# The last two tiles of a fused mixture and low-rank FFN kernel: high halves in a row, choices before additions

### What is the reference?

```python
# agg_w, agg_b: per sample, from a small MLP on cond_128 and a softmax over 8 mixtures
y   = einsum('boi,bih->boh', agg_w, x) + agg_b[:, :, None]      # x: (128, 32, 512) f32
xf  = y.reshape(-1, 512)
p   = softmax(xf @ gate_W.T)                                     # 8 experts
weights, sel = top_k(p, 2); weights /= weights.sum()
h   = einsum('td,erd->ter', xf, A) * (w_dense[:, :, None] * 2.0) # rank 8 for each expert
out = x + xf @ W_base.T + einsum('ter,eor->to', h, B)
```

### What does the change do?

For the last two tiles (30 and 31) TensorE multiplies both high halves one after the other; tile 31 has its high half in bank 3 and its low half in bank 0, which the tiles otherwise use for other things. VectorE does choice, scaling and residual of tile 30, then of tile 31, and then the additions of tiles 29, 30 and 31. ScalarE computes the exponential for tile 31 before it copies the transposed products of tile 30. `lora`, `choose` and `finish` take their banks as arguments; in all other tiles they have the banks of before.

```diff
+        LAST_A, LAST_B = 0, 3
...
 @block.scalar
-            for k in range(SLOTS):
+            for k in range(SLOTS - 1):
                 step((GROUPS - 1) * SLOTS + k, k, False, k >= SLOTS - 2)
+            exp_gap(TILES - 1, SLOTS - 1)
+            copy_hsT(TILES - 2, SLOTS - 2)
             copy_hsT(TILES - 1, SLOTS - 1)
...
 @block.vector
-            for k in range(SLOTS):
-                step((GROUPS - 1) * SLOTS + k, k, GROUPS - 1, False, k >= SLOTS - 2, False)
-            finish(TILES - 1, SLOTS - 1, GROUPS - 1, False)
+            for k in range(SLOTS - 2):
+                step((GROUPS - 1) * SLOTS + k, k, GROUPS - 1, False, False, False)
+            choose(TILES - 2, SLOTS - 2, OB + SLOTS % 2)
+            scale(TILES - 2, SLOTS - 2)
+            residual(TILES - 2, SLOTS - 2, GROUPS - 1)
+            choose(TILES - 1, SLOTS - 1, LAST_B)
+            scale(TILES - 1, SLOTS - 1)
+            residual(TILES - 1, SLOTS - 1, GROUPS - 1)
+            finish(TILES - 3, SLOTS - 3, GROUPS - 1, False, OA + 1, OB + 1)
+            finish(TILES - 2, SLOTS - 2, GROUPS - 1, False, OA, OB)
+            finish(TILES - 1, SLOTS - 1, GROUPS - 1, False, LAST_A, LAST_B)
...
 @block.tensor
-            for k in range(SLOTS):
-                step((GROUPS - 1) * SLOTS + k, k, GROUPS - 1, False, k >= SLOTS - 2, False)
-            turn_hs(TILES - 1, SLOTS - 1)
-            lora(TILES - 1, SLOTS - 1)
+            for k in range(SLOTS - 2):
+                step((GROUPS - 1) * SLOTS + k, k, GROUPS - 1, False, False)
+
+            high, low = slice(HALF, WIDE), slice(0, HALF)
+            t, k = TILES - 2, SLOTS - 2
+            pe.wait_ge(yhi_ready, t + 1)
+            pe.wait_ge(half_ready, t - 1)
+            base(t, k, ps[:, OB, 0:HALF + GA], high).then_inc(ga_done, 1)
+            turn_hs(t - 1, k - 1)
+            pe.wait_ge(yhi_ready, t + 2)
+            base(t + 1, k + 1, ps[:, LAST_B, 0:HALF + GA], high).then_inc(ga_done, 1)
+            pe.wait_ge(out_ready, t - 1)
+            base(t, k, ps[:, OA, 0:HALF], low, range(2))
+            lora(t - 1, k - 1, OA + 1, OB + 1)
+            base(t, k, ps[:, OA, 0:HALF], low, range(2, 3))
+            turn_hs(t, k)
+            base(t + 1, k + 1, ps[:, LAST_A, 0:HALF], low, range(2))
+            lora(t, k, OA, OB)
+            base(t + 1, k + 1, ps[:, LAST_A, 0:HALF], low, range(2, 3))
+            turn_hs(t + 1, k + 1)
+            lora(t + 1, k + 1, LAST_A, LAST_B)
```

More of the change, by code:

```diff
@@ L328, in _, with exp_gap @@
             nc.scalar.activation(w_sum[:], ps[:, 3, :], ACT.Copy).then_inc(wsum_ready, 1)
+            def exp_gap(t, k):
+                act.wait_ge(gap_ready, t + 1)
+                nc.scalar.activation(gap_exp[:, k % 2], gap[:, k % 2], ACT.Exp).then_inc(gap_exp_ready, 1)
             def step(t, k, first, last):
@@ L332, in step @@
                     copy_hsT(t - 1, (k - 1) % SLOTS)
-                act.wait_ge(gap_ready, t + 1)
-                nc.scalar.activation(gap_exp[:, k % 2], gap[:, k % 2], ACT.Exp).then_inc(gap_exp_ready, 1)
+                exp_gap(t, k)
                 if not last:
@@ L421, in link, with choose @@
                 dve.wait_ge(gate_step, LINKS * t + n)
-            def choose(t, k):
-                bank, gp = OB + k % 2, k % 2
+            def choose(t, k, bank):
+                gp = k % 2
                 scalar = agg_b[:, bass.ds(t, 1)]
@@ L462, in scale, with finish @@
                 nc.vector.tensor_tensor(hs_parts[:, gp, 1], hs[:], hs_parts[:, gp, 0], ALU.subtract).then_inc(hs_ready, 1)
-            def finish(t, k, turn, peeled):
+            def finish(t, k, turn, peeled, bank_a, bank_b):
                 dve.wait_ge(lora_done, 2 * t + 1)
@@ L469, in finish @@
                     dve.wait_ge(stored[k], 16 * turn)
-                nc.vector.tensor_tensor(o_sb[:, k, HALF:D], ps[:, OB + k % 2, 0:HALF], xb[:, k, HALF:D],
+                nc.vector.tensor_tensor(o_sb[:, k, HALF:D], ps[:, bank_b, 0:HALF], xb[:, k, HALF:D],
                                         ALU.add).then_inc(half_ready, 1)
                 dve.wait_ge(lora_done, 2 * t + 2)
-                nc.vector.tensor_tensor(o_sb[:, k, 0:HALF], ps[:, OA + k % 2, 0:HALF], xb[:, k, 0:HALF],
+                nc.vector.tensor_tensor(o_sb[:, k, 0:HALF], ps[:, bank_a, 0:HALF], xb[:, k, 0:HALF],
                                         ALU.add).then_inc(out_ready, 1)
@@ L486, in step @@
             def step(t, k, turn, first, last, peeled):
-                choose(t, k)
+                choose(t, k, OB + k % 2)
                 residual(t, k, turn)
-                if last and k == SLOTS - 1:
-                    scale(t, k)
                 if not first:
                     back = 1 if k == 0 else 0
-                    finish(t - 1, (k - 1) % SLOTS, turn - back, peeled)
-                if not (last and k == SLOTS - 1):
-                    scale(t, k)
+                    b = (k - 1) % SLOTS
+                    finish(t - 1, b, turn - back, peeled, OA + b % 2, OB + b % 2)
+                scale(t, k)
                 if not last:
@@ L584, in base, with lora @@
                 return last
-            def lora(t, k):
+            def lora(t, k, bank_a, bank_b):
                 pe.wait_ge(hsT_ready, t + 1)
-                for bank, cols in ((OB, slice(HALF, D)), (OA, slice(0, HALF))):
-                    out = ps[:, bank + k % 2, 0:HALF]
+                for bank, cols in ((bank_b, slice(HALF, D)), (bank_a, slice(0, HALF))):
+                    out = ps[:, bank, 0:HALF]
                     nc.tensor.matmul(out, hsT[:, k % 2], bT_hi[:, cols], start=False, stop=False, skip_group_check=True)
@@ L620, in sums, with step @@
                 last.then_inc(wsum_ps, 1)
-            def step(t, k, turn, first, last, peeled):
+            def step(t, k, turn, first, peeled):
                 if first:
@@ L642, in step @@
                 out, cols = ps[:, OA + k % 2, 0:HALF], slice(0, HALF)
-                split = 1 if last else 2
-                base(t, k, out, cols, range(split))
+                base(t, k, out, cols, range(2))
                 if not first:
[L648 to L651, removed]
+                    lora(t - 1, (k - 1) % SLOTS, OA + (k - 1) % 2, OB + (k - 1) % 2)
+                base(t, k, out, cols, range(2, 3))
+                mix(t + 2, (k + 2) % SLOTS, turn + (1 if k >= SLOTS - 2 else 0))
             pe.wait_ge(agg_by_act, 2 * SPT)
@@ L658, in _ @@
             for k in range(SLOTS):
-                step(k, k, 0, k == 0, False, k < 2)
+                step(k, k, 0, k == 0, k < 2)
             with pe.Fori(1, GROUPS - 1) as g:
                 for k in range(SLOTS):
-                    step(g * SLOTS + k, k, g, False, False, False)
-            for k in range(SLOTS):
-                step((GROUPS - 1) * SLOTS + k, k, GROUPS - 1, False, k >= SLOTS - 2, False)
-            turn_hs(TILES - 1, SLOTS - 1)
-            lora(TILES - 1, SLOTS - 1)
+                    step(g * SLOTS + k, k, g, False, False)
+            for k in range(SLOTS - 2):
[18 more added lines that the diff above has]
+            lora(t + 1, k + 1, LAST_A, LAST_B)
 _INS = ["x", "cond_128", "L0_cond_W0", "L0_cond_b0", "L0_cond_W1", "L0_cond_b1", "L0_cond_W2", "L0_cond_b2",
```

### What does the profiler show before the change?

How to read it: one execution, slowest core, us unless ns; L and a number is a source line. 1 busy time by engine, 2 the same in 40 slices (tenths; PEclk the granted TensorE clock), 3 DMA queues, 4 the chain that set the end, 5 groups by cost and what they waited for, 6 DMA issues and landing times.

```text
span 178.6 us, 4011 instructions
## 1 busy us (share of the span) xinstructions
PE 166.6 (93%) x1237; PEld 163.0 (91%) x1237; DVE 150.4 (84%) x614; ACT 51.2 (29%) x139; POOL 5.9 (3%) x18
## 2 busy tenths in 40 slices
PE   2789978999999999999999999999999999999872
PEld 1678977999999999999999999999999999999861
DVE  6577969888888889888888888888888898888873
ACT  3568962222222212222211222222222122222110
POOL 7211000000000000000000000000000000000000
PEclk9999999999999999999999999999999999999997
DMA  2895002334333333223333333333323232331113
GB/s 62 195 218 132 0 4 61 117 117 123 117 111 108 94 114 108 101 96 98 117 117 117 117 117 117 117 117 117 110 102 90 109 117 100 93 114 47 59 62 117
DMA packets 15001, 18.55 MB, mean 104 GB/s; under 512 B 5672, under 2 KB 6312, under 8 KB 14992
## 3 DMA queue, kind: packets, MB, share of 16 engines
q1 hardware_dynamic: 14896, 18.45, 32.8%
q0 software_dynamic: 96, 0.00, 0.0%
HBM read 10.05 MB, written 8.39 MB: 103 GB/s over the span
## 4 chain that ended last, share of the span: by engine, by line
PE 82%; DVE 6%; ACT 5%; issue 2%; DMA 2%; SPq 1%; DVEq 0%; ACTq 0%
PE ps L582 54%; PE ps L571 16%; PE ps L592 4%; PE ps L593 4%; ACT agg_bd L294 3%; PE ps L598 2%; DMA mix_raw<-in_L_cond_weight_dram 2%; PE ps L551 1%; ACT w_copy L282 1%; ACT y_hi L310 1%; SPq L171 1%; PE ps L519 0%; DVE o_sb L470 0%; DVE ga L433 0%; DVE mix_parts L367 0%
## 5 line engine op out<-in xcount | busy, mean ns | idle before, releaser
L582 PE MATMUL ps<-wT_hi,y_hi 128*128 128x328 f32 (+1 forms) x256 | 50.6, 320 | 1.4 <-ACT agg_bd L294 1.0
L582 PE MATMUL ps<-wT_lo,y_hi 128*128 128x328 f32 (+1 forms) x256 | 44.9, 297 | 0.0
L582 PE MATMUL ps<-wT_hi,y_lo 128*128 128x328 f32 (+1 forms) x256 | 44.8, 297 | 0.0
L582 PEld LDWEIGHTS ps<-wT_hi,y_hi 128*128 128x128 f32 x256 | 37.0, 192 | 2.3 <-ACT agg_bd L294 1.2
L582 PEld LDWEIGHTS ps<-wT_lo,y_hi 128*128 128x128 f32 x256 | 38.0, 189 | 0.0
L582 PEld LDWEIGHTS ps<-wT_hi,y_lo 128*128 128x128 f32 x256 | 37.7, 188 | 0.0
L571 PE MATMUL ps<-agg_bd,x_sb 128*128 (+1 forms) x256 | 35.4, 284 | 0.4 <-ACT agg_bd L294 0.4
L571 PEld LDWEIGHTS ps<-agg_bd,x_sb 128*128 128x128 f32 x256 | 32.8, 200 | 0.6 <-ACT agg_bd L294 0.6
L310 ACT ACTIVATE y_hi<-ps 128x512 fp32r<-128x512 f32 x32 | 19.1, 597 | 43.8 <-PE ps L571 43.7
L444 DVE SCALAR_TENSOR_TENSOR xb<-w_sum,agg_b,x_sb 128x512 f32<-128x512 f32 x32 | 23.9, 746 | 0.0
L415 DVE TENSOR_TENSOR y_lo<-ps,y_hi 128x512 fp32r<-128x512 f32 x32 | 21.9, 684 | 1.8 <-ACT y_hi L310 1.8
(11 more groups left out here) (93 smaller groups left out, 135.0 us busy)
## 6 DMA issues: line engine op xcount, KB each, us to landing
x_sb<-in_x_dram SPq DMA_DIRECT2D x32, 256.0 KB, 2.7
out_dram<-o_sb SPq DMA_DIRECT2D x31, 256.0 KB, 2.1
w_nat<-in_L_ffn_W_base_dram SPq DMA_DIRECT2D x4, 256.0 KB, 4.0
out_dram<-o_sb SPq DMA_DIRECT2D x2, 128.0 KB, 1.8
w_sb<-in_L_cond_W_dram SPq DMA_DIRECT2D x2, 64.0 KB, 2.1
mix_raw<-in_L_cond_weight_dram SPq DMA_DIRECT2D x4, 32.0 KB
ga_nat<-in_L_ffn_A_dram SPq DMA_DIRECT2D x1, 128.0 KB
b_nat<-in_L_ffn_B_dram SPq DMA_DIRECT2D x4, 32.0 KB, 4.1
```

The source lines that it names most:

```text
L582: last = nc.tensor.matmul(out, y[:, k % 2, c], w[:, c, cols], start=(term == 0 and c == 0), stop=(term == 2 and c == C - 1))
```

### What were the times without the change?

| what | value |
| --- | --- |
| time, median of 3 runs | 180.55 us (180.45 to 181.14) |
| time of the profiled execution | 180.42 us |
| its span in the trace | 178.6 us |
| TensorE busy | 166.6 us (93%) |
| VectorE busy | 150.4 us (84%) |
| ScalarE busy | 51.2 us (29%) |
| chain that ended last, by engine | PE 82%, DVE 6%, ACT 5% |
| PE busy in 168 to 172 us / 172 to 175.5 us | 3.55 of 4.00 us / 2.01 of 3.50 us |
| DVE busy in the same stretches | 2.96 of 4.00 us / 2.70 of 3.50 us |

### What did the forecast say?

VectorE was taken to set the end: 1.43 us of waits go, less 0.2 us for the scaling, about 1.2 us gained, with little loss at the stores. Forecast 179.4 us, range 178.9 to 180.4.

### Did it help?

The edit saved 0.58% of the run time.

The changed kernel takes 179.51 us (median of 6 runs, 179.13 to 179.6) against 180.46 us before (6 runs, 180.22 to 181.14). The ratio is 0.9942, with a 95% interval of 0.9925 to 0.996. The profiled execution took 179.58 us, and its span is 177.8 us (178.6 before).

A forecast was written before the change was run, and what follows sets the result against it.

The forecast's parts named there:

- The second wait: VectorE's 0.63 us wait for the last low-rank product, claimed to go, hidden behind the additions of tiles 29 and 30.
- The sum on VectorE: Tile 30 to last addition: 1.43 us of waits less 0.2, about 1.2 us gained; last addition starts near 174.6.
- The scaling's price: Scaling must wait for the choice's last step, the residual no longer between: 0.1 us for each of two tiles.
- The stores: Stores of tiles 29, 30 and 31, asked for within about 1.4 us: little loss, at most a few tenths.
- The step that was too short: 786 KB of three stores take 2.2 us, fitting between first issue near 173.6 and an undisturbed last store's data end.
- the predicted side: Whole kernel faster by over 0.5%, chance 0.66; within 0.5% 0.26, slower by over 0.5% 0.08.
- The feared other side: At the end, three stores one behind the other at 2.1 us each: about 182.0 us; no chance of its own.

### Why was the prediction right, and where a term was mis-sized?

**What makes the kernel faster.** VectorE, which sets the end, no longer stands still for the high half of the last tile. In the trace before, it waited 0.80 us ahead of the choice for tile 31, because TensorE could write tile 31's high half only after the addition of tile 29's high half had emptied the bank. The prediction said that a spare bank would take this wait away. With a spare bank for that half alone, and VectorE's order as before, the wait was gone, the stretch of VectorE from the start of tile 30's choice to the start of the last addition fell from 9.47 to 8.58 us, and the kernel took 179.64 us against 180.71. The whole change took 179.60 us beside it. The spare bank, with the place in TensorE's order that it allows, is thus the main cause of the measured gain.

The two belong together. In the trace before, TensorE itself stood still for the bank for only 0.45 us:

```profile
168.92 0.84 PE L582 MATMUL ps<-wT_hi,y_hi 128*128 128x328 f32 x4 [0.45 <-DVE o_sb L470]
```

Until then it multiplied tile 30's low half, which stood ahead of tile 31's high half. With the spare bank alone TensorE multiplied tile 31's high half from 167.61 to 169.57 us, ahead of two thirds of that low half, and VectorE's stretch fell by 0.89 us. With the bank and TensorE's order of before, about 0.80 - 0.45 = 0.35 us of the wait would have stayed; that is an estimate, no run has it.

**The second wait.** The prediction said that 0.63 us ahead of the last additions, spent on the round trip of the last scaled products over TensorE and ScalarE, would be covered by other work of VectorE. They were: with only the last tile's residual moved behind its scaling, and the old banks, the wait was gone, the stretch fell to 8.92 us, and the kernel took 180.31 us against 180.71. With the whole change, where that wait is gone too, the stretch is 8.10 us.

**The sum on VectorE.** The prediction took 1.43 us of waits, less 0.2 us because the scaling must now wait for the last step of the choice, and so 1.2 us. The trace shows 1.37 us. The scaling's price was right: 0.20 us from the start of that step to the scaling, with 0.09 us to the residual before, so 0.11 us for each of two tiles. What was left out is that an instruction behind a wait also loses the overlap with the one ahead of it. Between the last step of tile 30's scaling and the choice for tile 31 there were 1.02 us from start to start before, of which 0.80 counted as idle; the residual now starts 0.14 us after that same step, so the gap shrank by 0.88 us and not by 0.80. Ahead of the last additions it was 1.04 us, and is 0.33: 0.71 us and not 0.63. 0.88 + 0.71 - 0.22 = 1.37 us. The lines of the kernel before:

```profile
169.97 0.23 DVE L462 TENSOR_TENSOR hs_parts<-hs,hs_parts 128x64 f32<-128x64 f32 x1
...
172.25 0.17 DVE L440 TENSOR_TENSOR chosen<-rest,ga 128x8 f32<-128x8 f32 x1
172.34 0.74 DVE L444 SCALAR_TENSOR_TENSOR xb<-w_sum,agg_b,x_sb 128x512 f32<-128x512 f32 x1
...
174.43 0.41 DVE L473 TENSOR_TENSOR o_sb<-ps,xb 128x256 f32<-128x256 f32 x1
```

On chained VectorE instructions, the Trainium skill, page VectorE: DVE Perf Modes, section Rules for kernel authors, advises to "Minimize op *count*, not sems". Where that is read as a wait costing nothing, this case's traces do not agree for instructions this short: behind the same 0.17 us instruction, the next one starts after 0.20 us with a wait on it and after 0.09 us without, and the measurement decides.

**The stores.** This is the term that was mis-sized. The prediction put the bunched stores of the last three tiles at "little loss, at most a few tenths", and its sum carried no amount for them. The traces show about 0.3 us: the span ends 3.11 us after the start of the last addition, in two traces, and 2.79 us before. Of this, 0.17 us is the issue (the last store is asked for 0.66 us after that start, with 0.49 before), and the rest lies behind the issue (2.45 and 2.30 us to the end).

The step that was too short is where the data begin. The prediction had the 786 KB of the three tiles go out in 2.2 us from the first issue on, and so end before the data of an undisturbed last store would. In the changed kernel the first of these stores was issued at 173.81 us; the second line below is the rate from 174 to 178 us, in 40 slices of 0.1 us.

```profile
173.81 0.33 SPq L192 DMA_DIRECT2D out_dram<-o_sb  x1
...
GB/s 0 0 0 0 0 0 164 389 451 369 369 348 348 349 430 389 389 369 369 369 338 307 348 328 359 338 358 297 93 0 0 0 0 0 0 0 0 0 0 0
```

The data began only at about 174.6 us, 0.8 us behind that issue, and went out without a gap until about 176.9: 2.3 us, about the time that the prediction gave them, but begun too late to fit. They end 2.2 us after the start of the last addition. In the kernel before, where the rate falls between the stores, they end 1.9 us after it; by that an undisturbed last store would have ended its data at 176.6 us here, 2.0 us after 174.6.

With tiles 29 and 30 not stored at all, the span ended 2.82 us after the start of the last addition, and VectorE's 8.11 us were unchanged; with the spare bank alone, where VectorE's last wait keeps the stores of tiles 30 and 31 apart, it was 2.83 us with or without those stores. So the time is given back to stores that VectorE's own speed has pushed together. To move the additions of tile 29 ahead of the choice for tile 31 did not help the time (179.60 us), since tiles 30 and 31 still followed each other at once; the end was 2.98 us there.

The Trainium skill, page DMA: Bandwidth & Descriptors, section Anatomy of one DMA, fits a transfer that GpSimd issues as about 2.0 us plus its bytes at 436 GB/s; for a half store of 131 KB that is an estimate of 2.3 us. The stores here are issued by SyncE and took less: in the trace with the last tile's store alone, a half store landed 1.8 us after its issue, and the span ended 177.6 - 175.34 = 2.26 us after the issue of the second half. The measurement decides.

**The time.** 179.4 us was predicted and 179.51 measured, within the range, and on the predicted side. That the number came out so close is in part luck: the gain of VectorE was put 0.17 us too low (1.2 for 1.37), the cost of the stores about 0.3 us too low, and the two errors have opposite signs. The range, 178.9 to 180.4 us, also reached almost to the time of before. The gain of 0.58%, with an interval of 0.4 to 0.75%, leaves open whether it is over the 0.5% that the prediction held most likely. The feared other side, three stores one behind the other at 2.1 us each and a time of 182.0 us, did not come: their data went out as one block, at 346 to 378 GB/s in its full slices.

**What stays open.** By the traces, from tile 30's choice to the end of the span, the whole change should beat the bank alone by 0.2 us (8.10 + 3.11 against 8.58 + 2.83); by the medians it does by 0.04 us, and the ratios, 0.9942 (0.9922 to 0.9961) and 0.9938 (0.9913 to 0.9962), cannot tell them apart. What the new order of VectorE adds to the bank is thus shown in the traces and not in the times. The other parts of the change, tile 31's low half in bank 0 and ScalarE's new order, were not run by themselves.

### What carries over to other kernels?

A bank that is spare at the end of a pipeline can break a circle in which an engine waits for its own earlier output: here one bank for one half tile, with the matmuls moved up that it let start earlier, gave 1.07 us of time, as much as the whole change, and 0.89 of VectorE's 1.37 us. When the last wait of the engine that feeds the stores goes, look at what that wait did for the stores: about 0.3 of the 1.37 us won went back to stores that the wait had kept apart. Count their data from where they begin and not from the issue (0.8 us later here). Count a removed wait from start to start of the instructions around it and not by its idle time alone, and count each new wait on the instruction just ahead.

### What did the runs show of the hardware that was not expected?

- A wait on the instruction just ahead costs VectorE about 0.11 us more than an instruction that need not wait (0.20 against 0.09 us from start to start, behind the same 0.17 us instruction; the instruction that follows is the scaling in one case and the residual in the other).
- The issue of a half store on SyncE's queue took 0.33 us where the issue before it had ended 0.7 us earlier or more, and 0.42 to 0.46 us where it started within 0.07 us of the end of another one: 0.46 us for the first half with three stores in a row, 0.33 us with the stores of tiles 29 and 30 left out.
- The first step of tile 30's choice started between 166.34 and 167.07 us in eight traced executions of kernels that are the same up to there. Those 0.73 us are most of the size of the change's effect (0.95 us), so two traces are better compared from that step on than from the span's start.
